# A fused recurrent layer on eight cores: chunk 0 reordered, tokens also loaded channels first

**Profile.** The page is one execution under the profiler, slowest core; times in us unless marked ns, Lnnn a source line. Parts: engine busy times, 40 slices in busy tenths (PEclk is TensorE's granted clock), DMA queues, the critical chain, the costliest instruction groups (busy, mean ns, idle before and its releaser), DMA issues.

```text
span 3010.5 us, 42802 instructions; the slowest of 8 cores (2994.0 to 3010.5 us)
## 1 busy us (share of the span) xinstructions
PE 2827.3 (94%) x13606; PEld 1247.6 (41%) x13606; DVE 1960.7 (65%) x2814; ACT 1397.8 (46%) x1843; POOL 37.3 (1%) x56
## 2 busy tenths in 40 slices
PE   0665899999999999999999999999999999999999
PEld 0222344444444444444444444444444444444444
DVE  4788567584866758486675848667484866758382
ACT  0556164461726446171644617164461716446271
POOL 1001100000000000000000000000000000000000
PEclk9877999999999999999999999999999999999999
DMA  9788453453535344352534435253453525344341
GB/s 263 182 230 214 119 161 95 130 148 106 159 86 164 92 131 147 108 162 81 165 98 132 139 108 158 85 164 98 125 148 108 160 82 165 93 137 127 108 122 46
DMA packets 267836, 402.26 MB, mean 134 GB/s; under 512 B 97889, under 2 KB 98018, under 8 KB 267618
## 3 DMA queue, kind: packets, MB, share of 16 engines
q1 hardware_dynamic: 261010, 385.11, 43.9%
q0 software_dynamic: 6608, 14.43, 2.7%
HBM read 344.60 MB, written 48.23 MB: 130 GB/s over the span
## 4 chain that ended last, share of the span: by engine, by line
PE 68%; DVE 17%; issue 7%; DMA 4%; ACT 2%; DVEq 1%; SPq 0%; POOL 0%; POOLq 0%; ACTq 0%
PE PA L342 29%; PE PA L323 15%; PE PV L406 7%; PE PA L281 7%; PE PK L281 3%; PE PV L281 3%; DMA wv_s<-ring 3%; DVE ext L544 2%; DVE ext L571 2%; DVE pm L617 1%; DMA xld<-xd 1%; DVE den L566 1%; DVE xr L568 1%; DVE xr L554 1%; DVE num L584 1%
## 5 line engine op out<-in xcount | busy, mean ns | idle before, releaser
L323 PE MATMUL PA<-xn_ct,ring 128*128 128x512 bf16 x4096 | 918.9, 383 | 60.2 <-DVE ring L669 59.5
L342 PE MATMUL PA<-wpj,h 128*128 128x512 bf16 x4000 | 883.8, 379 | 7.0 <-ACT h L861 7.0
L323 PEld LDWEIGHTS PA<-xn_ct,ring 128*128 128x128 bf16 x4096 | 403.4, 99 | 556.3 <-issue 84.3
L342 PEld LDWEIGHTS PA<-wpj,h 128*128 128x128 bf16 x4000 | 389.2, 98 | 485.0 <-issue 19.8
L826 ACT ACTIVATE xg<-PA,scl 128x512 f32<-128x512 f32 x128 | 86.2, 686 | 789.2 <-PE PA L351 777.8
L544 DVE TENSOR_TENSOR_SCAN ext<-vw,ext,PK 128x512 f32<-128x512 f32 x128 | 163.9, 1281 | 298.6 <-PE PK L281 279.9
L861 ACT ACTIVATE h<-PA,vec,scl 128x512 bf16<-128x512 f32 x512 | 356.6, 776 | 1.6
L599 DVE TENSOR_TENSOR xg<-xg,PV 128x512 f32<-128x512 f32 x128 | 87.7, 685 | 311.3 <-PE PV L406 253.3
L861 ACT ACT_TABLE_LOAD x128 | 164.2, 1283 | 222.2 <-PE PA L329 221.3
L281 PE MATMUL PA<-xr,ring 128*128 128x512 bf16 x1024 | 225.2, 381 | 28.5 <-DVE xr L516 28.5
L406 PE MATMUL PV<-wo,sr 128*128 128x512 bf16 x1024 | 241.8, 382 | 8.1 <-DMA wo<-w_wo 8.1
(11 more groups left out here) (109 smaller groups left out, 2262.8 us busy)
## 6 DMA issues: line engine op xcount, KB each, us to landing
ring<-wfc_s SPq DMA_DIRECT2D x480, 256.0 KB, 2.9
xld<-xd SPq DMA_DIRECT2D x64, 512.0 KB, 5.6
xg<-xd SPq DMA_DIRECT2D x128, 256.0 KB, 3.0
y<-xg SPq DMA_DIRECT2D x128, 256.0 KB, 2.9
ring<-wr_s SPq DMA_DIRECT2D x120, 256.0 KB, 7.4
ring<-wk_s SPq DMA_DIRECT2D x120, 256.0 KB, 3.0
ring<-wv_s SPq DMA_DIRECT2D x120, 256.0 KB, 2.7
stg<-w_wfc SPq DMA_DIRECT2D x8, 2048.0 KB, 31.4
```

Source lines behind the costliest of these rows:

```text
L323: t = e.matmul(p, w[:, cb * 128:(cb + 1) * 128], xn_ct[:, o:o + 512], start=(cb == 0), stop=False)
L342: e.matmul(p, h[:, fb * 512 + tb * 128:fb * 512 + (tb + 1) * 128], wpj[:, o:o + 512], start=(fb == 0), stop=False)
```

**Old kernel.**

| | before |
|---|---|
| median of 3 runs | 3011.61 us |
| the profiled execution | 3012.07 us |
| its span, slowest core | 3010.5 us (cores 2994.0 to 3010.5) |
| TensorE busy | 2827.3 us (94%) |
| VectorE busy | 1960.7 us (65%) |
| ScalarE busy | 1397.8 us (46%) |
| start of chunk 1 on TensorE | 376.1 us |
| TensorE, 60 to 360 us | 27.9 to 49.0 us busy of each 60, granted clock 0.79 to 0.91 |
| VectorE, 120 to 300 us | 146.0 us busy of 180 |
| TensorE waiting for h, in all | 7.0 us, 14 times |

**Computes.**

```python
xn = _layernorm(x)                        # x: [16, 4096, 1024]
xx = previous token of xn (0 at the start)
xk, xv, xr = (xn * mix + xx * (1 - mix))  # three mixes
k, v, r = xk @ Wk.T, xv @ Wv.T, xr @ Wr.T
s = (sigmoid(r) * wkv(time_decay, time_first, k, v)) @ Wo.T   # scan over tokens
h = gelu(xn @ fake_quant(W_fc).T + b_fc + 2 * lora_fc)        # 4096 wide
g = silu(h @ fake_quant(W_proj).T + b_proj + 2 * lora_proj)
return x + s * g
# fake_quant: 8 bits, one scale per tensor, from the largest |w|
```

**Change tried.** In chunk 0 the token blocks are loaded ahead of everything else, blocks 2 and 3 into a place of their own; the bf16 r, k, v slabs are no longer stored there but cast again from f32 and stored in chunk 1. W_proj's loads are issued by ScalarE's queue. The tokens of chunk 1 are turned by TensorE. From chunk 2 on the transposing DMAs and the normalising of tokens-first blocks are gone: the tokens are also read from a second input `xt` (channels first), and mean and deviation per token are written to memory (`tok`) and read back to all partitions (`mb`, `rb`). VectorE subtracts and multiplies in `spread`. Two banks of PA trade places for `project(i, 0)` and `middle2(i)`.

```diff
+        MOVED = {41: 1, 42: -1}
         def bank_a(n):
+            if n >= A_LEN:
+                n += MOVED.get(n % A_LEN, 0)
...
 # TensorE, chunk 0
                 middle2(0)
+                for tb in range(4):
+                    turn(1, tb)
                 magnitude(1)
                 project_first()
                 for g in range(3):
                     project_end(0, g)
+                project(0, 3)
                 for g in range(3):
                     output(0, g)
-                for g in range(3, 8):
+                project_end(0, 3)
+                output(0, 3)
+                for g in range(4, 8):
...
 # VectorE
+                def spread(c, cb):
+                    k = 8 * (c - 2) + cb
+                    raw = xraw[:, cb % 4 * 512:(cb % 4 + 1) * 512]
+                    e.wait_ge(q_xt[cb % 4], 16 * (2 * (c - 2) + cb // 4 + 1))
+                    if cb == 0:
+                        e.wait_ge(q_mb, 32 * (c - 1))
+                        e.wait_ge(pe_fc, 8 * c)
+                        e.wait_ge(v_pv, c + 1)
+                    e.tensor_tensor(raw, raw, mb[:, :], ALU.subtract).then_inc(v_xs, 1)
+                    e.wait_ge(v_xs, k + 1)
+                    e.tensor_tensor(xn_ct[:, cb * XW + 2:cb * XW + 514], raw, rb[:, :],
+                                    ALU.mult).then_inc(v_xt, 1)
...
-                            if db == 1:
-                                normalise(i + 1, 0)
-                                normalise(i + 1, 1)
-                                previous(i + 1)
-                            if db == 3:
-                                stats(i + 1, 2)
-                                stats(i + 1, 3)
-                            if db == 5:
-                                normalise(i + 1, 2)
-                                normalise(i + 1, 3)
+                        if ahead and db == 1:
+                            previous(i + 1)
+                            stats(i + 1, 2)
+                            stats(i + 1, 3)
                     wkv_tail(i, 7)
                     for g in range(8):
+                        if ahead and g == 0:
+                            for cb in range(4):
+                                spread(i + 1, cb)
+                                mix(i + 1, cb)
                         final(i, g)
-                        if ahead and 1 <= g <= 4:
-                            mix(i + 1, 2 * g - 2)
-                            mix(i + 1, 2 * g - 1)
+                        if ahead and g in (1, 2):
+                            for cb in (2 * g + 2, 2 * g + 3):
+                                spread(i + 1, cb)
+                                mix(i + 1, cb)
...
 # ScalarE, chunk 0
+                for tb in range(4):
+                    turned(1, tb)
                 inverse(0, 7)
...
 # GpSimd
+                for s in range(2):
+                    e.wait_ge(q_x[s], 16 * 2)
                 for db in range(8):
                     cast_slab(slab_r(0, db), w_wr, db)
...
+                e.wait_ge(v_qd, 12)
+                for db in range(8):
+                    cast_slab(slab_r(1, db), w_wr, db)
+                for db in range(8):
+                    cast_slab(slab_k(1, db), w_wk, db)
+                    cast_slab(slab_v(1, db), w_wv, db)
+                e.wait_ge(pe_T, 8)
+                for c in range(2, NCH):
+                    t = tok[c % 2 * 2:c % 2 * 2 + 2, :]
+                    e.wait_ge(v_ag, 4 * c + 4)
+                    e.wait_ge(a_rs, 2 * c + 2)
...
+                    e.wait_ge(q_tok, 32 * (c - 1))
+                    if c > 2:
+                        e.wait_ge(v_xt, 8 * (c - 2))
+                    e.dma_start(out=mb[:, :], in_=t[0:1, :].broadcast_to([128, TC])
+                                ).then_inc(q_mb, 16)
...
 # SyncE
-                def turn(c):
...
-                            e.dma_start_transpose(
-                                out=xn_ct[:, cb * XW + 16 + tb * 128:
-                                          cb * XW + 16 + (tb + 1) * 128],
-                                in_=xnn[:, o:o + 128]).then_inc(q_T[cb], 16)
...
-                for db in range(8):
-                    keep_cast(slab_r(0, db), wr_s, db)
...
-                    keep_cast(slab_k(0, s), wk_s, s)
-                    keep_cast(slab_v(0, s), wv_s, s)
...
+                            if i == 1:
+                                if db > 0:
+                                    keep_cast(slab_k(1, db - 1), wk_s, db - 1)
+                                    keep_cast(slab_v(1, db - 1), wv_s, db - 1)
+                            else:
+                                fetch_slab(slab_k(i, db), wk_s, db)
+                                fetch_slab(slab_v(i, db), wv_s, db)
```

More of the change, by code:

```diff
@@ L23 @@
 ROWS = 2 * 4096
-XW = TC + 16
+XW = TC + 2
 NSLAB = 56
@@ L71, in is_cast, with is_rounded, is_kept, kept @@
 def is_cast(n):
-    return n < 8 or (n < NSLAB and (n - 8) % 6 < 2)
+    if n < NSLAB:
+        return n < 8 or (n - 8) % 6 < 2
+    return n < NSLAB + 8 or (n < 2 * NSLAB and (n - NSLAB - 8) % 6 >= 4)
+def is_rounded(n):
+    return n < NSLAB and not is_cast(n)
+def is_kept(n):
+    return is_rounded(n) or (n >= NSLAB and is_cast(n))
 def landed(n):
-    if n < NSLAB:
-        return 16 * sum(1 for m in range(n % RING, n + 1, RING) if is_cast(m))
-    return 16 * (n // RING - NSLAB // RING + 1)
+    return 16 * sum(1 for m in range(n % RING, n + 1, RING)
+                    if is_cast(m) == is_cast(n) and not is_rounded(m))
+def kept(n):
+    return 16 * sum(1 for m in range(n % RING, n, RING) if is_kept(m))
 FC_REST = [fb for fb in range(FB) if fb % 4]
@@ L98, in build_nc @@
     xd = din("xd", [ROWS, C])
+    xt = din("xt", [NCH * C, TC])
     y = nc.dram_tensor("y", [ROWS, C], F32, kind="ExternalOutput").ap()
@@ L111, in scratch @@
         return nc.dram_tensor(name, shape, BF16, kind="Internal").ap()
+    tok = nc.dram_tensor("tok", [4, TC], F32, kind="Internal").ap()
     wk_s = scratch("wk_s", [C, C]); wv_s = scratch("wv_s", [C, C])
@@ L131, in build_nc @@
         ring = sb("ring", [128, RING * 1024], BF16)
+        mb = sb("mb", [128, 512])
+        rb = sb("rb", [128, 512])
         xg = sb("xg", [128, 5 * 512])
@@ L167, in build_nc @@
         e1, ab, ee = terms_f[:, 0:512], terms_f[:, 512:1536], terms_f[:, 1536:2048]
+        xraw = xnn[:, :].bitcast(F32)
         def place(n, count=1):
@@ L198, in build_nc @@
         v_scale = sem("v_scale"); v_inv = sem("v_inv"); v_qd = sem("v_qd")
-        v_fq = sem("v_fq"); v_tr = sem("v_tr"); v_q1 = sem("v_q1"); v_bs = sem("v_bs")
+        v_xs = sem("v_xs"); v_xt = sem("v_xt"); v_fq = sem("v_fq"); v_tr = sem("v_tr"); v_q1 = sem("v_q1"); v_bs = sem("v_bs")
         v_st = sem("v_st"); v_ag = sem("v_ag"); v_xn = sem("v_xn")
@@ L211, in build_nc @@
         q_hml = sem("q_hml"); q_wo = sem("q_wo")
-        q_T = [sem(f"q_T{cb}") for cb in range(CB)]
         q_stg = [sem(f"q_stg{s}") for s in range(8)]
         q_pj = [sem(f"q_pj{s}") for s in range(1, 8)]
-        q_tr = sem("q_tr")
+        q_tr = sem("q_tr"); q_tok = sem("q_tok"); q_mb = sem("q_mb")
+        q_xt = [sem(f"q_xt{s}") for s in range(4)]
         q_rr = [sem(f"q_rr{s}") for s in range(5)]
@@ L255, in open_a @@
                 def open_a(n):
-                    if n >= 4:
+                    if n >= A_LEN and n % A_LEN in (41, 42, 45):
+                        e.wait_ge(a_A, n - 3 + {41: 1, 42: -1, 45: 1}[n % A_LEN])
+                    elif n >= 4:
                         e.wait_ge(a_A, n - 3)
@@ L260, in slab @@
                 def slab(n):
-                    if n < NSLAB and not is_cast(n):
+                    if is_rounded(n):
                         e.wait_ge(v_fq, 4 * ((n - 8) // 6) + (n - 8) % 6 - 1)
@@ L265, in slab, with turn @@
                     return slot(n)
-                def turn(tb):
-                    e.wait_ge(v_xn, tb + 1)
+                def turn(c, tb):
+                    e.wait_ge(v_xn, 4 * c + tb + 1)
                     if tb >= 2:
-                        e.wait_ge(a_T, tb - 1)
+                        e.wait_ge(a_T, 4 * c + tb - 1)
+                    elif c > 0:
+                        e.wait_ge(v_e1, 8 * (c - 1) + 7 + tb)
                     for cb in range(CB):
@@ L287, in middle @@
                     for cb in range(CB):
-                        if i > 0:
-                            e.wait_ge(q_T[cb], 64 * i)
-                        o = cb * XW + 16
+                        if i == 1 and cb == 0:
+                            e.wait_ge(a_T, 8)
+                        if i > 1:
+                            e.wait_ge(v_xt, 8 * (i - 2) + cb + 1)
+                        o = cb * XW + 2
                         t = e.matmul(p, afc[:, cb * 128:(cb + 1) * 128],
@@ L411, in _ @@
                 for tb in range(4):
-                    turn(tb)
+                    turn(0, tb)
                 receive(0)
@@ L453, in _, with tokens @@
             def _(e):
```

(156 more changed lines are left out.)

1 line of the change is left out of this document (removed).

**Predicted.** It took TensorE to bound the kernel from chunk 1 on, and loads, stores and VectorE to bound chunk 0. 3011.6 - 35 (chunk 0) + 70 (stalls) - 5 (swapped bank) gave about 3041 us; predicted 3040 us, range 2980 to 3085.

**Outcome.** The kernel now needs 6.8% more time.

The changed kernel takes 3212.96 us (median of 4 runs, 3207.09 to 3226.02), 1.0678 times the time before, 95% interval [1.0664, 1.0693]: slower by about 201 us. The profiled execution took 3226.02 us, its slowest core's span is 3224.5 us (cores 3127.3 to 3224.5). TensorE starts chunk 1 at 361.2 us instead of 376.1 us, so chunk 0 gained 15 us. The loss lies behind it.

The account below looks back on a forecast made before the run.

Parts of the forecast that it names:

- The stall behind the final product: From chunk 1 on, four spreads and mixes before the first final product: 5 us of TensorE stall per chunk, 70 us.
- Chunk 0: Before chunk 1 begins: tokens first, slab stores out, a product in the wait for wo; about 35 us gained.
- The early tokens: Chunk 0: tokens loaded first give 12 us, as the largest weight still needs the whole of W_fc.
- The wait for wo: Chunk 0: a product put into TensorE's 8.1 us wait for wo gives 7 us.
- The turning of chunk 1's tokens: Chunk 0: four new copies on ScalarE ahead of the last inverse take 4 us back.
- the waits for rounded slabs: Chunk 0: TensorE's 59.5 us of slab waits shrink by a third, 20 us, VectorE being 81% busy there.
- The casts in chunk 1: Chunk 1: its casts should fit; no cost was put down.
- The swapped banks: After chunk 0: the swapped bank returns about 5 us of the 7.0 us of waits for h.
- The rival that the prediction named: Scan's tail ends early, stall under 2 us, chunk 0 gains 45 us: about 2985 us; faster given 0.24.

**Why the prediction had the side right and the size wrong.**

The forecast was 3040 us, slower by 28 us; the kernel takes 3213 us, slower by 201 us. The main cause of the measured loss is two waits of TensorE that come back in every chunk from the first or second on, one for the final product, behind VectorE's new order, and one for slabs (the pieces of the weights that are fetched into a ring of eight), behind the write of the means and deviations to memory, together with TensorE's lower clock behind each of them. With the final products moved ahead of VectorE's new work and the means written only once the kernel takes 2994 us; with either edit alone, 3090 us. Two steps of the prediction failed here: it charged a stall with its length only, and it had no term for writing the means; a third, in chunk 0, was too large by 17 us. The profiled spans of the slowest cores add up: 14.9 us gained before chunk 1, 7.0 us gained by the wait for h, 68.2 us lost to the late final product, 97.7 us to late slabs, and 70.1 us to the lower clock (TensorE busy 2901.9 us, against 2831.8 us with both edits). That is 214.1 us, and the span went from 3010.5 to 3224.5 us. The last term is a difference of busy times: 35.9 us of it went with the new order taken away alone, 33.5 us with the means written once alone. On the average core the span grew by 173 us only: the late slabs hit the cores unequally, and the slowest sets the time.

- **The stall behind the final product: right.** The prediction summed four spreads and mixes on VectorE (the subtracting, multiplying and mixing of the next chunk's tokens) ahead of the final product that frees a bank, and put 5 us per chunk, 70 us in all. The trace has 68.2 us in 14 waits; putting the final products first removed every one.
- **The rows behind a stall: left out, 70 us.** The sum charged a wait with its length only. After 4.6 us of idling, eight products took 3.57 us instead of 1.89 us and the next 32 took 7.82 us instead of 7.07 us, at a granted clock of 0.50 at first. So this stall costs about half as much again. The profile before had rows that showed it: in chunk 0 the granted clock was about 0.8, and the 32 expansion products took 8.4 to 9.7 us after waits of 7 to 12 us, against 7.07 us without a wait. Two of these rows:

```profile
126.61 7.07 PE L323 MATMUL PA<-xn_ct,ring 128*128 128x512 bf16 x32
...
150.05 9.71 PE L323 MATMUL PA<-xn_ct,ring 128*128 128x512 bf16 x32 [12.49 <-DVE ring L669]
```

- **The means sent round by memory: no term at all, 97.7 us and its share of the clock.** The prediction priced the operations that read the means and not the two DMAs that write them. These write 512 values of 4 bytes each with a stride, and take some 20 us per chunk on the slowest core to land; in the chunk looked at, slabs meanwhile landed in 17 to 21 us instead of 2.8 us, and TensorE stood. Writing the means only once took TensorE's waits for slabs from 97.7 to 4.7 us. With pieces of 16 bytes and the final products first the kernel took 2988 us, as good as without the writes, though it leaves the values in another order than the later operations need.
- **Chunk 0: 35 us expected, 15 us gained.** Four terms made up the 35 us. The early tokens gave the 12 us expected (the quantising scale of W_fc, which needs the largest weight, came at 96 instead of 108 us). The wait for wo, with its slow rows, gave 10 us instead of 7. The turning of chunk 1's tokens, in front of the scale of W_proj, cost 8 us instead of 4. The term that failed is the fourth, that the waits for rounded slabs would shrink by a third, 20 us, once the stores of the r, k and v slabs were taken out: they went from 59.5 to 56.4 us, and the eight steps of chunk 0, in which TensorE waits for them, took 152 us after, 153 before. The stores of k and v no longer stood in the chain, and the loads of W_proj took their place: by the traces VectorE waited 18.0 us for stores before (the first line) and 16.4 us for these loads after (the second).

```profile
DVE ring L669 <- DMA wk_s<-ring: 18.0, 4, 6.9
```

```profile
DVE pm L693 <- DMA xg<-w_wpj: 16.4, 5, 5.6
```

This is read from the two traces alone; no run took these loads away.

- **The casts in chunk 1: nearly right.** That the k and v slabs cast a second time there "should fit" came to 5.6 us of waits for them, 3.8 us of it while the first write of the means was under way, and 1.6 us for an expansion slab.
- **The swapped banks: as forecast.** The 7.0 us of waits for h vanished; 5 us had been put down. No run took the swap away alone.
- **The rival that the prediction named, a stall under 2 us and 2985 us in all**, did not come by itself: the scan's tail was still followed by 18 us of VectorE work. Where the runs took the stall and the writes of single elements away, the time was 2994 and 2988 us. That this is close to the figure named is in part luck: the rival counted on 45 us from chunk 0, which gave 15 us.

**What to carry to other kernels.**

On an engine that is almost never idle, as TensorE here, a new wait costs its length and the slow rows behind it; take both from a place of the profile where the engine has waited already. Price each new DMA by its pieces and not by its bytes alone, and ask which transfers run beside it: here two writes of 2 KB per chunk cost far more than the 2 MB of token loads added beside them. Look at all cores: the slowest sets the time, and a delay that falls unequally costs more than its average. Work put into an idle stretch of an engine belongs behind the operation that another engine waits for, even when the stretch looks long enough.

**What the runs showed of the hardware.**

Two writes of 512 pieces of 4 bytes, issued by GpSimd, took about 20 us to land on the slowest core (GpSimd's wait for them, divided by 14 chunks, is 13 to 20 us over the eight cores), and while they were under way 256 KB loads of another queue landed in 17 to 21 us instead of 2.8 us. As 128 pieces of 16 bytes they landed in 3.7 and 4.5 us and TensorE no longer waited for those loads. In stretches before and beside the 4-byte writes (window, its length, busy us and rows of TensorE, its weight loads, VectorE, ScalarE and GpSimd, then granted clock, DMA share and GB/s) the core's DMA moved little though the view counts it as busy:

```profile
1190.00:1200.00 10.00, 10.00 (x50) 4.31 (x48) 9.00 (x14) 8.73 (x12) 0.00 (x0) 1.00 0.47 131
...
1210.00:1215.00 5.00, 2.59 (x12) 0.97 (x10) 4.55 (x6) 2.58 (x4) 0.00 (x0) 1.00 1.30 58
1215.00:1220.00 5.00, 0.60 (x2) 0.28 (x3) 4.12 (x8) 0.00 (x0) 0.00 (x0) 0.61 0.77 25
1220.00:1225.00 5.00, 4.19 (x16) 1.30 (x15) 0.00 (x0) 1.59 (x2) 0.01 (x1) 0.71 0.77 145
```

That is 58 and 25 GB/s at a DMA share of 1.30 and 0.77, against 131 GB/s at 0.47 in the 10 us before the writes (the shares as the view prints them); in the last 5 us, in which the writes end, it moves 145 GB/s. The cores were not hit alike: with the means written in every chunk the spans of one execution ran from 3127 to 3224 us, with the means written once and VectorE's order as in the change from 3081 to 3090 us.
